# Weights in four pieces, new slot tables for the scan stage, four banks for the last tail

## What was changed

A load of a wide weight becomes four loads of a quarter each, issued in four successive slots; only the first of them finds what all wait for not yet done. The tables of the slots are all new. The tail of the last batch has a ring of its own, on the four banks that held the decays. The scan stage's first input is loaded at the end of `attend`, ahead of its weights, and its buffer is made outside of `mix`.

```diff
-        def load_wide(eng, name):
+        def load_wide(eng, name, j):
+
             src = {"xr": a["L1_cond_W_in"][:, 0:DI], "z": a["L1_cond_W_in"][:, DI:2 * DI],
                    "out": a["L1_cond_W_out"], "full": a["L1_cond_W_full"], "proj": a["L1_cond_Wproj"]}[name]
-            eng.dma_start(wide[name], src.rearrange("(c p) n -> p c n", p=P)).then_inc(arrived[name], 16)
+            n = src.shape[0] // P // PIECES
+            c = slice(j * n, (j + 1) * n)
+            eng.dma_start(wide[name][:, c, :], src.rearrange("(c p) n -> p c n", p=P)[:, c, :]).then_inc(arrived[name], 16)
...
                 sp.wait_ge(r0.full, r0.at(B - 1, "f", TT - 1))
-                load_wide(sp, "xr")
-                load_wide(sp, "z")
+                sp.wait_ge(xm_out, 16)
+                sp.dma_start(XM2[:], xm_d[0]).then_inc(arrived["xm"], 16)
+                for name in ("xr", "z"):
+                    for j in range(PIECES):
+                        load_wide(sp, name, j)
                 store_ot(B - 1)
...
-        PE_XR = ((0, 0), (1, 2), (2, 3), (3, 4), (5, 6), (6, 6), (6, 7), (8, 10))
-        PE_Z = ((10, 11), (11, 11), (15, 15), (21, 21), (22, 22), (22, 24), (24, 24), (26, 26))
-        PE_XD = (12, 12, 13, 14)
-        PE_DT1 = (15, 17, 19, 19)
-        PE_C = 18
-        PE_P = ((29, 29), (29, 30), (31, 31), (33, 33))
-        PE_DT0 = (3, 4, 8, 9)
-        PE_O = ((2, 2, 2, 3), (5, 5, 5, 7), (14, 15, 15, 15), (21, 21, 22, 22))
-        PE_CT = ((11, 11), (15, 16), (22, 23), (26, 26))
-        PE_F = ((12, 12, 12, 13), (17, 18, 19, 19), (23, 24, 25, 25), (27, 28, 29, 30))
-
-        ACT_CONV0 = {0: 0, 2: 1, 3: 2, 6: 3, 7: 4, 8: 5, 9: 6, 10: 7}
-        ACT_UD = {0: (0, 1), 1: (2, 3), 7: (4, 5), 8: (6, 7)}
+        PE_XR = ((0, 0), (1, 1), (3, 3), (3, 3), (4, 5), (6, 6), (7, 8), (9, 10))
+        PE_Z = ((10, 11), (11, 11), (15, 15), (21, 21), (21, 22), (22, 24), (24, 25), (25, 26))
+        PE_XD = (12, 12, 13, 13)
+        PE_DT1 = (15, 16, 19, 19)
+        PE_C = 16
+        PE_P = ((29, 30), (31, 31), (31, 31), (33, 34))
+        PE_DT0 = (4, 4, 9, 10)
+        PE_O = ((2, 2, 3, 3), (5, 7, 8, 8), (14, 15, 16, 16), (21, 21, 22, 22))
+        PE_CT = ((11, 11), (16, 17), (24, 24), (27, 27))
+        PE_F = ((12, 13, 13, 13), (19, 19, 20, 20), (24, 24, 25, 26), (27, 29, 30, 30))
+
+        ACT_CONV0 = {0: 0, 2: 1, 4: 2, 6: 3, 7: 4, 8: 5, 9: 6, 11: 7}
+        ACT_UD = {0: (0, 1), 1: (2, 3), 3: (4, 5), 6: (6, 7)}
         ACT_SILU_U = {12: (0, 1, 2, 3), 13: (4, 5, 6, 7)}
-        ACT_Z = {12: 0, 15: 1, 16: 2, 21: 3, 24: 4, 25: 5, 26: 6, 28: 7}
-        ACT_DT1 = {18: (0, 1), 20: (2, 3)}
-        ACT_DT0 = {5: (4, 5), 11: (6, 7)}
-        ACT_SILU_Z = {4: (0, 1, 2, 3), 22: (4, 5, 6, 7)}
-        ACT_P = {29: 0, 32: 1, 33: 2, 37: 3}
-        ACT_O = {5: 0, 10: 1, 16: 2, 24: 3}
-        ACT_LN = {7: 0, 14: 1, 22: 2, 25: 3}
-        ACT_NORM = {11: 0, 15: 1, 23: 2, 26: 3}
-        ACT_CT = {12: (0, 0), 13: (0, 1), 17: (1, 0), 19: (1, 1), 24: (2, 0), 25: (2, 1), 28: (3, 0), 29: (3, 1)}
-        ACT_OUT = {35: (0, 1, 2, 3)}
+        ACT_Z = {12: 0, 13: 1, 17: 2, 22: 3, 24: 4, 26: 5, 28: 6, 30: 7}
+        ACT_DT1 = {17: (0, 1), 21: (2, 3)}
+        ACT_DT0 = {6: (4, 5), 11: (6, 7)}
+        ACT_SILU_Z = {3: (0, 1, 2, 3), 22: (4, 5, 6, 7)}
+        ACT_P = {30: 0, 32: 1, 35: 2, 37: 3}
+        ACT_O = {5: 0, 10: 1, 18: 2, 24: 3}
+        ACT_LN = {9: 0, 13: 1, 21: 2, 25: 3}
+        ACT_NORM = {11: 0, 15: 1, 24: 2, 26: 3}
+        ACT_CT = {12: (0, 0), 13: (0, 1), 18: (1, 0), 20: (1, 1), 24: (2, 0), 25: (2, 1), 27: (3, 0), 29: (3, 1)}
+        ACT_OUT = {37: (0, 1, 2, 3)}
 
         DVE_CONV = {1: 0, 2: 1, 3: 2, 5: 3, 6: 4, 7: 5, 9: 6, 10: 7}
         DVE_XD, DVE_C = 15, 18
-        DVE_STATS = {5: 0, 13: 1, 18: 2, 23: 3}
-        DVE_NEWTON = {9: 0, 14: 1, 22: 2, 24: 3}
-        DVE_F = {14: 0, 21: 1, 25: 2, 33: 3}
-
-        POOL_DU1 = {20: 0, 21: 1, 23: 2, 26: 3}
-        POOL_DU0 = {5: 4, 11: 5, 17: 6, 21: 7}
-        POOL_SKIP, POOL_ADD0 = {2: 0, 3: 1, 4: 2, 5: 3, 8: 4, 10: 5, 13: 6, 15: 7}, {2: 0, 3: 1, 4: 2, 5: 3}
+        DVE_STATS = {8: 0, 11: 1, 19: 2, 24: 3}
+        DVE_NEWTON = {9: 0, 14: 1, 22: 2, 25: 3}
+        DVE_F = {16: 0, 21: 1, 26: 2, 33: 3}
+
+        POOL_DU1 = {23: 0, 24: 1, 25: 2, 27: 3}
+        POOL_DU0 = {5: 4, 12: 5, 25: 6, 28: 7}
+        POOL_SKIP, POOL_ADD0 = {1: 0, 3: 1, 4: 2, 5: 3, 8: 4, 13: 5, 14: 6, 16: 7}, {1: 0, 3: 1, 5: 2, 6: 3}
         POOL_ADD1 = {0: 4, 1: 5, 2: 6, 3: 7}
-        POOL_OUT = {35: 0, 37: 1, 38: 2, 40: 3}
-
-        SP_B, SP_OUT, SP_OT, SP_GATE, SP_XM, SP_PROJ, SP_FULL = 13, 13, 27, 21, 13, 25, 5
-        SP_X1 = {17: 0, 25: 1, 34: 2, 39: 3}
+        POOL_OUT = {36: 0, 37: 1, 38: 2, 39: 3}
+
+        SP_B, SP_OUT, SP_OT, SP_GATE, SP_XM, SP_PROJ, SP_FULL = 16, 8, 23, 29, 2, 25, 2
+        SP_X1 = {18: 0, 20: 1, 24: 2, 39: 3}
         SP_STORE = {38: 0, 39: 1, 40: 2, 41: 3}
-        SP_XR, SP_Z = 20, 5
+        SP_XR, SP_Z = 18, 3
 
         PE_O_EARLY, ACT_O_EARLY, PE_P_END, ACT_P_END = (10, 12, 14, 16), {11: 0, 13: 1, 15: 2, 17: 3}, ((18, 18), (20, 20), (22, 22), (24, 24)), {19: 0, 21: 1, 23: 2, 25: 3}
-        PE_O_END, PE_CT_END = ((2, 2), (3, 3), (4, 4), (5, 5)), ((6, 6), (8, 8), (10, 10), (12, 12))
-        PE_F_END = ((7, 7, 7, 7), (9, 9, 9, 9), (11, 11, 11, 11), (13, 13, 13, 13))
+        PE_O_END, PE_CT_END = ((2, 2), (3, 3), (4, 4), (5, 5)), ((6, 6), (7, 7), (9, 9), (11, 11))
+        PE_F_END = ((8, 8, 8, 8), (10, 10, 10, 10), (12, 12, 12, 12), (13, 13, 13, 13))
         ACT_LN_END, ACT_NORM_END = {6: 0, 8: 1, 10: 2, 14: 3}, {6: 0, 8: 1, 10: 2, 14: 3}
         ACT_CT_END = {12: (0, 0), 13: (0, 1), 15: (1, 0), 16: (1, 1), 18: (2, 0), 19: (2, 1), 21: (3, 0), 22: (3, 1)}
-        ACT_OUT_END = {17: (0,), 20: (1,), 23: (2,), 24: (3,)}
-        DVE_O_END, DVE_STATS_END, DVE_NEWTON_END, DVE_F_END = {5: 0, 7: 1, 9: 2, 11: 3}, {5: 0, 7: 1, 9: 2, 11: 3}, {6: 0, 8: 1, 10: 2, 14: 3}, {16: 0, 19: 1, 22: 2, 24: 3}
-        SP_OT_END, SP_XM_START, SP_PROJ_END, POOL_OUT_END, SP_X1_END = 12, 28, 12, {18: 0, 21: 1, 24: 2, 25: 3}, {14: 0, 17: 1, 20: 2, 23: 3}
+        ACT_OUT_END = {20: (0,), 23: (1,), 24: (2,), 25: (3,)}
+        DVE_O_END, DVE_STATS_END, DVE_NEWTON_END, DVE_F_END = {5: 0, 7: 1, 9: 2, 11: 3}, {5: 0, 7: 1, 9: 2, 11: 3}, {6: 0, 8: 1, 10: 2, 14: 3}, {19: 0, 22: 1, 23: 2, 24: 3}
+        SP_OT_END, SP_XM_START, SP_PROJ_END, POOL_OUT_END, SP_X1_END = 12, 28, 12, {20: 0, 23: 1, 24: 2, 25: 3}, {14: 0, 17: 1, 20: 2, 23: 3}
...
-        order += [use for s in range(SLOTS) for use in tail_uses(B - 1, s)]
         ring = Ring(bank[6:8], sem("ring_full"), {"act": sem("ring_act"), "dve": sem("ring_dve")}, order)
+
+        last_ring = Ring(bank[0:4], sem("last_full"), {"act": sem("last_act"), "dve": sem("last_dve")},
+                         [use for s in range(SLOTS) for use in tail_uses(B - 1, s)])
...
-                def weights(name, *key):
-                    sp.wait_ge(ring.full, ring.at(*key))
-                    load_wide(sp, name)
+                def weights(name, j, *key):
+                    if j in range(PIECES):
+                        sp.wait_ge(ring.full, ring.at(*key))
+                        load_wide(sp, name, j)
...
-                    if s == of(p, SP_FULL, 0):
-                        weights("full", p, "p3")
+                    home = of(p, ring, last_ring)
+                    weights("full", s - of(p, SP_FULL, 0), p, "p3")
...
-                            if b + 1 < B and s == SP_XR:
-                                weights("xr", p, "o3")
+                            if b + 1 < B:
+                                weights("xr", s - SP_XR, p, "o3")
...
-                            if s == SP_OUT:
-                                weights("out", n, "xr7")
-                            if p is not None and s == SP_Z:
-                                weights("z", p, "f3")
+                            weights("out", s - SP_OUT, n, "xr7")
+                            if p is not None:
+                                weights("z", s - SP_Z, p, "f3")
                         if p is not None:
                             tail(p, s + SLOTS)
                         if s == SP_GATE:
                             load_gate(b)
                         if s == (SP_OT if n is not None else SP_OT_END):
                             load_heads(b)
-                        if s == (SP_PROJ if n is not None else SP_PROJ_END):
-                            weights("proj", *((n, "z7") if n is not None else (p, "f3")))
-
-                load_xm(0)
...
                     first = of(p, 0, HC)
                     for t, k in at(of(p, PE_O, PE_O_END), s):
                         if k == 0:
+                            if p == B - 1 and t == 0:
+                                pe.wait_ge(scanned, 2 * B * UNITS)
                             if t == 0:
-                                pe.wait_ge(arrived["out"], min(p + 1, B - 1) * 16)
```

(72 more changed lines are left out.)

6 lines of the change are left out of this document (3 added, 3 removed).

## What the kernel has to compute

```python
xz = xm @ W_in;  xr, z = jnp.split(xz, 2, axis=-1)
u = silu(conv4(xr) + b_conv)                  # causal, per channel
dt, Bm, Cm = jnp.split(u @ W_x, [64, 80], axis=-1)
delta = softplus(dt @ W_dt + b_dt)
def step(h, inp):                             # over the 512 steps
    d_t, B_t, C_t, u_t = inp
    h = jnp.exp(d_t[:, :, None] * A[None]) * h + (d_t * u_t)[:, :, None] * B_t[:, None, :]
    return h, jnp.sum(h * C_t[:, None, :], axis=-1)
...
ssm_out = ((ys + u * D_param) * silu(z)) @ W_out
attn_out = heads @ Wproj + bproj
combined = jnp.concatenate([ssm_out, attn_out], axis=-1)
full = silu(_ln(combined) @ W_full + b_full)
return x + gate[:, None, :] * full
```

## The kernel as it stood

| what | before |
|---|---|
| time, median of 3 runs | 3813.27 us (3806.51 to 3813.51) |
| profiled execution, its time and its span | 3809.16 us and 3807.3 us |
| PE, DVE, ACT, POOL busy over the span | 86%, 67%, 52%, 50% |
| of 2280 to 2400 us: PE, DVE, ACT, POOL busy | 99.99, 88.74, 69.12, 77.83 us of 120 |
| of 2400 to 2520 us: PE, DVE, ACT, POOL busy | 103.12, 114.97, 84.77, 86.89 us of 120 |
| of 3720 to 3807 us: PE, DVE, ACT, POOL busy | 61.34, 34.09, 24.76, 18.26 us of 87 |

### One profiled run, no edit

How to read it: one execution, slowest core, us unless ns; L and a number is a source line. 1 busy time by engine, 2 the same in 40 slices (tenths; PEclk the granted TensorE clock), 3 DMA queues, 4 the chain that set the end, 5 groups by cost and what they waited for, 6 DMA issues and landing times.

```text
span 3807.3 us, 36220 instructions
## 1 busy us (share of the span) xinstructions
PE 3292.6 (86%) x12362; PEld 1708.2 (45%) x12362; DVE 2557.9 (67%) x3208; ACT 1963.5 (52%) x3386; POOL 1899.3 (50%) x1163
## 2 busy tenths in 40 slices
PE   7899999999999997777988887888888888888867
PEld 3344444444444443444544544544444544444543
DVE  3253535344444434787897897997997997987974
ACT  2234433343434333655765764764765774775642
POOL 0122221212121212767676776786786776776672
PEclk9999999999999999789999998998998999999978
DMA  5101010110101021214334333423433332333231
GB/s 179 69 1 47 1 47 1 47 43 5 48 1 47 1 78 32 63 52 114 86 105 111 100 101 101 130 75 102 128 85 114 107 111 89 105 114 94 67 100 45
DMA packets 117880, 280.37 MB, mean 74 GB/s; under 512 B 11889, under 2 KB 12001, under 8 KB 114626
## 3 DMA queue, kind: packets, MB, share of 16 engines
q1 hardware_dynamic: 101314, 226.73, 17.6%
q0 software_dynamic: 13824, 50.34, 7.0%
q10 hardware_dynamic: 2560, 0.98, 0.1%
HBM read 193.85 MB, written 33.83 MB: 60 GB/s over the span
## 4 chain that ended last, share of the span: by engine, by line
PE 21%; DVE 14%; issue 8%; DMA 6%; POOL 5%; ACT 5%; SPq 0%; POOLq 0%; DVEq 0%; ACTq 0%
PE bank L1563 9%; DVE HS L1437 6%; DVE acc L1446 5%; PE bank L1578 5%; POOL HS L1174 4%; PE bank L1649 3%; PE bank L1664 2%; DMA acc<-terms 2%; DMA brep<-b_d 2%; DMA comb<-ot_d 2%; DVE U L1471 2%; ACT bank L1266 1%; PE bank L1647 1%; POOL DU L1189 1%; PE bank L1587 1%
## 5 line engine op out<-in xcount | busy, mean ns | idle before, releaser
L1174 POOL TENSOR_TENSOR HS<-DU,brep 128x1024 f32<-128x1024 f32 x512 | 1229.4, 2413 | 508.3 <-PE bank L1578 445.0
L1437 DVE TENSOR_TENSOR_SCAN HS<-bank,HS 128x1024 f32<-128x1024 f32 x512 | 1164.0, 2280 | 190.4 <-ACT bank L1266 168.6
L1578 PE MATMUL bank<-ident,HS 128*128 128x128 f32 x4096 | 628.4, 298 | 310.7 <-DVE acc L1446 238.7
L354 POOL TENSOR_TENSOR PR<-PR,rrec 128x512 f32<-128x512 f32 x256 | 260.0, 1039 | 1160.5 <-DVE rrec L612 1160.5
L1266 ACT ACTIVATE bank<-delta,aneg 128x511 f32<-128x511 f32 x1024 | 660.2, 683 | 280.3 <-DVE HS L1437 279.5
L1578 PEld LDWEIGHTS bank<-ident,HS 128*128 128x128 f32 x4096 | 503.1, 152 | 595.1 <-DVE HS L1437 297.1
L1446 DVE SCALAR_TENSOR_TENSOR acc<-bank,C,acc 128x512 f32<-128x512 f32 x768 | 534.1, 736 | 97.5 <-PE bank L1578 61.9
L1563 PE MATMUL bank<-XM,w_l 128*128 128x512 f32 x1024 | 494.0, 627 | 29.0 <-DVE U L1471 15.0
L441 ACT ACTIVATE PR<-bank,nsmax 128x512 f32<-128x512 f32 x256 | 173.4, 682 | 373.2 <-DVE nsmax L608 373.2
L714 PE MATMUL bank<-w_l,NT 128*128 128x512 f32 x768 | 344.7, 597 | 4.9 <-ACT NT L393 4.9
L1563 PEld LDWEIGHTS bank<-XM,w_l 128*128 128x128 f32 x1024 | 193.5, 200 | 240.3 <-issue 200.3
(11 more groups left out here) (173 smaller groups left out, 3893.1 us busy)
## 6 DMA issues: line engine op xcount, KB each, us to landing
brep<-b_d SPq DMA_DIRECT2D x256, 256.0 KB, 3.4
acc<-terms POOLq DMA_DIRECT2D x96, 512.0 KB, 5.2
w_l<-in_L_cond_W_in SPq DMA_DIRECT2D x14, 2048.0 KB, 9.0
w_l<-in_L_cond_W_full SPq DMA_DIRECT2D x8, 2048.0 KB, 10.3
w_l<-in_L_cond_W_out SPq DMA_DIRECT2D x7, 2048.0 KB, 11.0
X<-in_x SPq DMA_DIRECT2D x8, 1024.0 KB, 5.2
x_d<-X SPq DMA_DIRECT2D x8, 1024.0 KB, 4.7
xm_d<-XM SPq DMA_DIRECT2D x8, 1024.0 KB, 3.9
```

Source lines behind the costliest of these rows:

```text
L354: nc.gpsimd.tensor_tensor(p, p, rrec[:, hp % 2, t, e:e + 1].to_broadcast([P, T]), ALU.mult).then_inc(pnorm, 1)
L1174: nc.gpsimd.tensor_tensor(HS[:, u % DEEP], DU[:, chunks(j, s), :], brep[:, m % 3, :].unsqueeze(1).to_broadcast([P, UC, T]), ALU.mult).then ...
L1437: nc.vector.tensor_tensor_scan(h, dA[:, u % 2].rearrange("p i t -> p (i t)"), h, 0.0, ALU.mult, ALU.add).then_inc(scanned, 1)
L1578: last = nc.tensor.transpose(y_bank[t % 2][:, i * P:(i + 1) * P], h, ident[:])
```

## Measured

Change in run time: -1.7%.

The changed kernel took 3746.75 us (3739.81 to 3749.57, four runs); the kernel before took 3811.36 us in its four runs. The ratio is 0.9827, with a 95% interval of 0.9811 to 0.9843: 64.6 us less. The profiled execution's span fell from 3807.3 to 3745.2 us, by 62.1 us.

A forecast was written before the change was run, and what follows sets the result against it. The prediction took TensorE and VectorE, each busy some 85% of a batch, to bound the scan stage; savings of 50, 5, 6 and 3 us summed to 64 us, giving 3749 us, range 3700 to 3803.

The forecast's parts named there:

- The row of B: Scan stage: GpSimd's 9.1 us wait per batch for a row behind W_out nearly goes, 64 us, counted as 50.
- the strongest way to a slower kernel: Scan stage: rows behind xr's wait, scans behind ScalarE; 12 us more per batch, 3830 us; chance of slower 0.08.
- The heads ahead of the projection's weights: Projection: heads enter the queue first; TensorE's 14.8 us wait in six becomes one for the last weight piece; 5 us.
- The last tail on four banks: Kernel's end: three gaps like the 2.12 us of transposing and scaling between full products go on four banks; 6 us.
- The prefetch: Scan stage's first input: hides at most a transfer like the 1 MB of 5.5 us; counted as 3 us.

## Review

### Why the prediction was right in its time and wrong in its reason

The main cause of the 64.6 us is the new compute slots, and not the transfers. With the new slots of the compute engines alone (transfers as before, weights in one piece, start and end as changed) the kernel took 3755.9 us, 54.5 us less than the 3810.4 us of the kernel before beside it, and a batch 269.9 us, against 276.8 us before and 269.5 us after. With the new transfers alone (slots of before, start and end as changed) it took 3793.4 us and a batch 276.7 us. That the sum of 64 us met the measured time was luck.

**The row of B: 50 us forecast; the step that failed.** The prediction took GpSimd's wait of 9.1 us per batch for a row of B, which stood behind W_out in the queue, and counted it nearly whole, 7 x 9.1 = 64 us, cut to 50. It was sized by the wait of an engine that runs ahead of the bottleneck. From scan 21 to 31 of a half (counted from 0), where the row was late, VectorE, which scans what GpSimd makes, stood 1.6 us per batch for GpSimd's products and 2.0 us for sums that GpSimd adds to `acc` by transfers: 3.6 us, and not 9.1 us. Three measurements bear on it. With nothing changed but the weights in four pieces, GpSimd's wait for that row fell from 9.05 to 5.55 us per batch, the two waits of VectorE from 3.6 to 0.8 us, and the time by 0.62% (interval 0.4 to 0.84%), 2.9 us per batch: 7 x 2.9 = 20 us. The 5.55 us that were left no longer kept VectorE waiting for a product. With all the new transfers on the old slots the row was not late there at all; VectorE's two waits fell to 0.6 us, but its waits for TensorE's transposes rose from 1.4 to 4.4 us (its granted clock there was 0.84 of full speed instead of 0.90), and the stretch was 42.5 us instead of 43.0 us. And with all the new compute slots the stretch took 39.7 us with GpSimd still waiting 8.95 us for the row, and 38.9 us in the kernel after, where the row is not late in it: 0.8 us. The late row lay on the chain that ended last in every batch, and still only a part of its wait counted.

Nor did the change take the wait away: the kernel after shows 56.4 us in six, against 54.6 us in six before. The wait has passed to the other half, behind the weights of xr, which are asked for at slot 18 while what they wait for comes at slot 22; the queue stood still for 22 us (2143.13 to 2165.11 us) and GpSimd waited 9.09 us for the row. The prediction named just this, together with scans put behind ScalarE, as the strongest way to a slower kernel, with 12 us per batch. The late row came, and cost little: the stretch in which it lies is 122.9 us, 123.3 us before and 122.5 us with the new compute slots alone, where no row is late in it. VectorE's waits for ScalarE's decays became shorter, 82.6 us instead of 122.8 us from 1900 to 3540 us.

The Trainium skill says in "DMA: Bandwidth & Descriptors", section "Anatomy of one DMA — SWDGE (gpsimd) path", that a semaphore wait happens on the issuing sequencer ahead of dispatch, and the DMA engines themselves wait for none. The trace agrees: in those 22 us no row was issued behind the wait, though xr's weights are in four pieces.

**What made the gain in its place.** Two groups of slots. First, GpSimd's four products for the next batch, moved from slots 20, 21, 23 and 26 to 23, 24, 25 and 27 and nothing else, gave 3793.0 us, 0.55% less (interval 0.38 to 0.71%). After the late row GpSimd then makes four products for the scans in a row and catches up; from scan 21 to 31 it is 40.1 us instead of 43.0 us, above all since VectorE waits less for the additions that GpSimd issues (0.3 us per batch instead of 2.0 us). The four pieces shorten the same stretch, and the gains do not add up: it was 39.4 us with the pieces alone, 39.7 us with all the new compute slots and no pieces, 38.9 us with both. Second, the new slots of the projection and of the batch's tail (with the steps of a batch's second half) alone gave 3787.1 us, 0.66% less (interval 0.51 to 0.8%). Before, ScalarE stood 14.96 us before the first projected tile, and VectorE 9.82 us for the decays behind it. Taking that tile a slot later lets VectorE do a scan more in the wait; from scan 31 to the second scan of the next half it is 13.7 us instead of 16.6 us. The projection's slots alone shrank that hole too, by 2.6 us, and gave 2.4 us back in the next half: 3810.6 us, no change. Only with the tail's new slots did it stay.

In the profiled runs, the two groups take 15.4 and 22.1 us from the time between the first and the last scan, 37.5 us together, of the 46.9 us that all the compute slots took. For the other 9.4 us the runs name no slot. The traces show where some of it may lie: with all the new compute slots VectorE no longer stands for ScalarE's decays from scan 21 to 31 (3.8 us per batch before, 3.4 us with GpSimd's products later), while its waits for additions there grew from 2.0 to 3.2 us. TensorE's granted clock is a part that no run separates: over the seven batches it was 0.93 of full speed before, 0.92 with the new transfers alone, 0.94 with the new compute slots alone and 0.95 after, and the same 6352 matmuls kept TensorE busy for 1636.6, 1669.3, 1625.0 and 1611.8 us.

**The heads ahead of the projection's weights: 5 us forecast.** With the new transfers alone the projection's stretch is 1.7 us shorter (16.6 to 14.9 us), 12 us in seven batches, and TensorE's wait for the heads is gone, but the whole batch is no shorter. What took it back is read next. The term isn't in the time by itself.

**What the new transfers cost.** W_out's pieces now go out as two of the sums that skip VectorE are added to `acc` by transfers of GpSimd. The kernel after, transfers issued from 2250 to 2262 us (count, KB, median us to landing):

```profile
w_l<-in_L_cond_W_out SPq DMA_DIRECT2D x3, 512.0 KB, 8.9
acc<-terms POOLq DMA_DIRECT2D x2, 512.0 KB, 9.4
```

The same two additions in the kernel before, issued from 2275 to 2285 us, with no weights beside them:

```profile
acc<-terms POOLq DMA_DIRECT2D x2, 512.0 KB, 5.5
```

The kernel after again: the tile that waits for the first of its two, and two pieces of the chain that ended last (start us, us, what):

```profile
2263.12 1.27 ACT L1298 ACTIVATE terms<-bank,C 128x512 f32<-128x512 f32 x2 [4.72 <-DMA acc<-terms]
```

```profile
2252.76 10.34 DMA acc<-terms
...
2296.07 8.92 DMA acc<-terms
```

Beside W_out the additions take 9.4 us instead of 5.5 us, and ScalarE waits 4.72 us for them. The chain that ran through a late row in each batch before now runs through such additions, twice in six of the seven batches, for 8.3 to 10.3 us each; the second of them goes beside the transfer of the heads, which moved too. Before, W_out met one later addition, issued just ahead of it, which took 7.2 us, and VectorE waited 1.48 us for it. From 1900 to 3540 us ScalarE waited 22.8 us in six for additions in the kernel after, 19.9 us in six with the new transfers alone, and 2.7 us in six with the new compute slots alone. The front half up to scan 21 grows from 93.8 us to 96.8 us with the new transfers alone and to 95.2 us in the kernel after; VectorE's waits for decays in it grow from 4.8 us per batch to 8.3 and 8.7 us. W_out's collision with the rows was thus exchanged for one with the additions. The Trainium skill says in "DMA: Bandwidth & Descriptors", section "Issuing engines are not separate DMA queues", that transfers started by different engines end up on the same 16 DMA engines and interleave; the 9.4 against 5.5 us agree. That this collision takes those 3 us was read from the trace and not tried alone; with the new transfers alone TensorE's granted clock in that stretch was also lower, 0.94 of full speed instead of 0.97.

**The last tail on four banks: 6 us forecast, about 6 us seen.** From the last scan's start to the end it was 75.6 to 77.3 us in the five kernels with two banks, and 70.3 to 71.2 us in the three with four. The chain of the kernel after (start us, us, what) shows the end:

```profile
3705.84 7.10 PE bank L1572 x16
3712.95 0.88 PE bank L1685 x8
3713.82 6.87 PE bank L1572 x16
3720.69 0.87 PE bank L1685 x8
3721.56 13.75 PE bank L1572 x32
```

The full products follow one another with 0.88 us of transposes between them, or none, where 2.12 us lay before (from 3778.95 to 3781.07 us): the three gaps went from 6.4 to 1.8 us. The first of these products took 7.10 us instead of 8.80 us, which the prediction did not have and no run explains. The end's own slots changed together with the banks in all three kernels, so that no run tells the two apart.

**The prefetch: 3 us forecast, 5 us seen.** TensorE's first product of the scan stage, before and after:

```profile
1496.87 3.75 PE L1563 MATMUL bank<-XM,w_l 128*128 128x512 f32 x4 [10.56 <-DMA XM<-xm_d]
```

```profile
1492.43 7.84 PE L1572 MATMUL bank<-XM,w_l 128*128 128x512 f32 x14 [5.62 <-DVE small L1551]
```

The gap before it is 10.56 us and 5.62 us; it is 5.6 to 6.1 us in the three kernels with the prefetch and 10.2 to 11.8 us in the five without.

So the sum of 64 us met the 64.6 us by way of a wrong term: 50 us for the row, where the four pieces alone brought 20 us and all the new transfers on the old slots 2.5 us between the first and the last scan, and nothing for the compute slots, which the prediction saw only as a risk and which brought 46.9 us.

### What to carry to other kernels

Price a wait by the idle time of the bottleneck behind it, not by that of the engine that waits: of GpSimd's 9.05 us per batch 3.6 us reached VectorE, and taking the wait away made the stretch 0.5 us shorter where TensorE came next, and 0.8 us where the slots were new. Leaving the wait and moving other work out of the catch-up after it won 2.4 us of a batch. Ahead of a wait that can't be shortened, let the engine that it blocks first finish what the bottleneck lives on, and then look at the next stage for what is given back. A transfer moved out of one collision should be checked for the next one, on all queues.

### What the runs showed of the hardware that was not expected

An accumulating transfer of 512 KB from one buffer of the core to another, issued by GpSimd, took 9.4 us (median of two) beside three pieces of weights of 512 KB each in the other queue, and 5.5 us in the kernel before, with no weights beside it; the pieces themselves took 8.9 us at the median. The weights slowed a transfer that stands in another queue.
